# Layer norm in an eight-block transformer kernel: half of the normalised token tiles written by GpSimd instead of VectorE

**Trace summary.** One profiled execution on the slowest core, in us unless ns is written; L12 is line 12 of the kernel. 1 busy time (PEld: TensorE's weight loads), 2 busy tenths in 40 slices (PEclk: granted clock), 3 DMA queues, 4 the chain that ended last, 5 costly groups with the idle time before them and its releaser, 6 DMA issues. The chain is left out here.

```text
span 2960.1 us, 49226 instructions
## 1 busy us (share of the span) xinstructions
PE 2676.2 (90%) x16572; PEld 2171.2 (73%) x16572; DVE 1842.8 (62%) x3757; ACT 1361.7 (46%) x2852; POOL 451.7 (15%) x559
## 2 busy tenths in 40 slices
PE   6999999999998888889888987999898797999898
PEld 5988988988887666666666666888777685555677
DVE  6666666666665766666666665666634366555576
ACT  4454454554543355555554553333412134666333
POOL 1111011011010112220222111222100022111111
PEclk9999999999998999999999997999867598988899
DMA  1000000000001000000000000111100100000011
GB/s 56 15 4 18 14 4 18 14 4 18 0 1 31 26 10 4 9 5 9 8 5 9 0 1 28 48 48 43 32 4 4 50 0 15 2 2 2 23 33 33
DMA packets 31603, 47.77 MB, mean 16 GB/s; under 512 B 8180, under 2 KB 21924, under 8 KB 30372
## 3 DMA queue, kind: packets, MB, share of 16 engines
q1 hardware_dynamic: 31540, 46.95, 5.2%
HBM read 45.89 MB, written 1.05 MB: 16 GB/s over the span
## 5 line engine op out<-in xcount | busy, mean ns | idle before, releaser
L375 DVE TENSOR_REDUCE negmax<-PS 128x1 f32<-128x1024 f32 (+7 forms) x512 | 444.2, 872 | 448.4 <-PE PS L273 240.9
L347 ACT ACTIVATE probs<-PS,negmax 128x1024 f32<-128x1024 f32 (+7 forms) x512 | 427.1, 836 | 166.9 <-DVE negmax L375 162.4
L288 PE MATMUL PS<-ident,probs 128*128 128x128 f32 x2752 | 399.3, 278 | 15.2 <-ACT PT L355 10.2
L288 PEld LDWEIGHTS PS<-ident,probs 128*128 128x128 f32 x2752 | 308.2, 143 | 43.3 <-ACT PT L355 15.9
L162 PE MATMUL PS<-XTH,WH 128*128 128x512 f32 (+1 forms) x688 | 278.3, 404 | 19.0 <-DVE QTL L689 11.2
L271 PE MATMUL PS<-KRH,QS 128*128 128x512 f32 (+2 forms) x640 | 258.1, 403 | 19.7 <-DVE KRL L701 14.2
L162 PE MATMUL PS<-XTL,WH 128*128 128x512 f32 (+1 forms) x688 | 275.1, 400 | 0.0
L162 PE MATMUL PS<-XTH,WL 128*128 128x512 f32 (+1 forms) x688 | 274.6, 399 | 0.0
L355 ACT ACTIVATE PTH<-PS 128x512 fp32r<-128x512 f32 x256 | 139.1, 596 | 248.3 <-PE PS L288 248.3
L271 PE MATMUL PS<-KRL,QS 128*128 128x512 f32 (+2 forms) x640 | 230.6, 365 | 0.0
L355 ACT ACTIVATE PT<-PS 128x512 f32<-128x512 f32 (+2 forms) x288 | 151.2, 525 | 152.5 <-PE PS L288 152.4
(11 more groups left out here) (236 smaller groups left out, 6207.5 us busy)
## 6 DMA issues: line engine op xcount, KB each, us to landing
raw<-f_wgu SPq DMA_DIRECT2D x34, 256.0 KB
raw<-a_w SPq DMA_DIRECT2D x8, 1024.0 KB, 4.7
raw<-f_wgu SPq DMA_DIRECT2D x28, 176.0 KB
rawo<-a_wo SPq DMA_DIRECT2D x17, 256.0 KB, 2.6
rawd<-f_wd SPq DMA_DIRECT2D x34, 128.0 KB
raw<-a_w SPq DMA_DIRECT2D x8, 384.0 KB, 3.0
WE<-f_w SPq DMA_DIRECT2D x1, 3072.0 KB, 12.8
rawd<-f_wd SPq DMA_DIRECT2D x28, 88.0 KB
```

The lines of the kernel that those rows point to most:

```text
L288: mm = nc.tensor.transpose(c.PS[:, T_BANK + m % 2, b * P:(b + 1) * P], c.probs[:, n % RING, (4 * j + b) * P:(4 * j + b + 1) * P], c.ident[ ...
L347: nc.scalar.activation(c.probs[:, n % RING, 0:p.keys[n]], unit_scores(c, p, n), ACT.Exp, bias=c.negmax[:, n % RING:n % RING + 1], accum_ou ...
L375: nc.vector.tensor_reduce(c.negmax[:, n % RING:n % RING + 1], unit_scores(c, p, n), AX.X, ALU.max, negate=True).then_inc(s.max, 1)
```

**Starting point.**

| | before |
|---|---|
| time, median of 3 runs | 2965.67 us |
| the three runs | 2965.67, 2956.69, 2967.77 us |
| span of the profiled execution (its own time is not listed apart) | 2960.1 us |
| PE matmul busy | 2676.2 us, 90% |
| DVE busy | 1842.8 us, 62% |
| ACT busy | 1361.7 us, 46% |
| POOL busy | 451.7 us, 15% |

**Computes.**

```python
def _layernorm(x, axis=-1, eps=1e-05):
    m = jnp.mean(x, axis=axis, keepdims=True)
    v = jnp.var(x, axis=axis, keepdims=True)
    return (x - m) / jnp.sqrt(v + eps)
...
x = x + _L0_attn_ref(_layernorm(x, axis=-1), ...)
x = x + _L0_ffn_ref(_layernorm(x, axis=-1), ...)
... the same for layers 1, 2 and 3
```

**Change tried.** POOL writes the odd tiles of XN and DVE the even ones. POOL does so before its first weight remainders in each block. PE waits for two of each engine's tiles before the first transposes and for four of each before the second. The second use of the transposes in block a2, whose input is written by DVE alone, keeps its wait.

```diff
-LN_SEMS = "stats aggr var std rstd xn xt xth xtl"
+LN_SEMS = "stats aggr var std rstd xn xp xt xth xtl"
@@ ln_vector
     dve.wait_ge(s.rstd, 1)
-    for t in range(NT):
+    for t in range(0, NT, 2):
         nc.vector.tensor_scalar(c.XN[:, t, :], c.X[:, t, :], c.mv[:, t, 0:1], c.rstd[:, t:t + 1],
                                 ALU.subtract, ALU.mult).then_inc(s.xn, 1)
+
+
+def ln_pool(pool, nc, c, s):
+
+    pool.wait_ge(s.rstd, 1)
+    for t in range(1, NT, 2):
+        nc.gpsimd.tensor_scalar(c.XN[:, t, :], c.X[:, t, :], c.mv[:, t, 0:1], c.rstd[:, t:t + 1],
+                                ALU.subtract, ALU.mult).then_inc(s.xp, 1)
@@ xt_tensor
-def xt_tensor(pe, nc, c, s):
+def xt_tensor(pe, nc, c, s, alone=False):
 
     for q in range(2):
-        pe.wait_ge(s.xn, 4 * (q + 1))
+        if alone:
+            pe.wait_ge(s.xn, 4 * (q + 1))
+        else:
+            pe.wait_ge(s.xn, 2 * (q + 1))
+            pe.wait_ge(s.xp, 2 * (q + 1))
@@ rot_attention (blocks a0, a1), gpsimd
+            ln_pool(pool, nc, c, s)
             for n in range(WPARTS):
                 split_low(n, n + 1)
@@ linear_attention, tensor
-            xt_tensor(pe, nc, c, o2)
+            xt_tensor(pe, nc, c, o2, alone=True)
```

**Estimate beforehand.** PE is busy 90% of the span, so only eight short waits at the layer norm could change. Gains of 2.2 us in a0 and 1.3 in a1, others likeliest 0, gave -3.5 us: 2962 us, range 2953 to 2970.

**Effect.** Change in run time: +0.30%.

The kernel became slightly slower: 2972.08 us at the median of 20 runs (2961.26 to 2979.73) against 2962.44 us of the kernel before (20 runs, 2951.08 to 2967.77). The ratio is 1.0030, 95% interval 1.0021 to 1.0039: 6.2 to 11.6 us were lost, 8.9 us by the ratio and 9.6 us between the two medians. The profiled execution spans 2967.7 us against 2960.1. PE's busy time is the same (2675.2 us against 2676.2), DVE's fell from 1842.8 to 1830.0 us, and POOL's rose from 451.7 to 491.6 us.

A forecast was written before the change was run, and what follows sets the result against it.

The forecast's parts named there:

- POOL's two-input operation on 128x256 takes 0.73 us; I take that as the upper estimate for its tile: At the norm's tiles: POOL's tile costs at most 0.73 us, so a block loses up to 0.2 us.
- the likeliest 0: Blocks other than a0 and a1: their changes sum to between +1 and -3 us, most likely 0.
- DVE gets one tile in per POOL operation: Blocks a0 and a1: beside POOL's WL operations of 2.43 us, eight DVE tiles take 6.73 and 4.14 us.
- The clear gain is elsewhere: Blocks a0 and a1: XN tiles before WL spare DVE's tiles the long WL operations, 2.2 and 1.3 us less.
- In f0 nothing follows: Block f0: no effect, since the chain there waits for the weights' DMA until 937.25.
- f1 probably likewise: Block f1: probably no effect either, as in f0, where the chain waits for the weights' DMA.
- The other side, 2974 us: Strongest slower case: POOL's tile about 1.3 us, DVE held, second transposes wait; five blocks lose 2 us each, about 2974 us.

**Why the prediction was wrong.**

**The outcome and its cause.** Forecast were 2962 us, 3.5 us less than before; the kernel took 2972.08 us against 2962.44 us of the kernel before, a ratio of 1.0030 (1.0021 to 1.0039), about 8.9 us more. The cause is the price of the normalising instruction on GpSimd: 1.28 us for a tile of 128x256 where VectorE needs 0.41. TensorE's first transposes wait for two such tiles and start 2.88 us after rstd instead of 1.48; the second ones wait again and start after 5.28 us instead of 3.24; and in the blocks f1, a2, a3 and f3 the first projection comes 1.9 to 2.1 us later. The eight stretches from rstd to the first projection sum to 98.41 us against 89.48, 8.9 us more. With the same split, waits and order but a GpSimd instruction of 0.65 us for the tile (a subtraction alone, in the two-tensor form) the sum is 85.56 us and the kernel took 0.9969 of the time before (0.9958 to 0.9981).

**The step that failed: "POOL's two-input operation on 128x256 takes 0.73 us; I take that as the upper estimate for its tile".** POOL is GpSimd, and from this bound followed at most 0.2 us lost in a block. It was no upper bound. With the form varied block by block in one kernel the same shape cost 0.44 us as a copy, 0.65 as a subtraction of two tensors, 0.86 as one multiply by a constant, 1.08 with two constants and 1.27 as in the change. The number of tensor inputs does not order these prices. The Trainium skill, GPSIMD Engine Reference, section 4.1 "Engine selection", calls one-input operations on GpSimd "roughly line-rate"; the copy bears that out (0.44 us against 0.41 for VectorE's TENSOR_SCALAR on a tile), TENSOR_SCALAR does not, at two to three times that. In the forecast's sum, the six blocks behind the likeliest 0 lost 8.7 us, and a0 and a1 together lost 0.3 us where 3.5 were to be won. The forecast started from 2965.67 us, the median of three runs, where 20 runs give 2962.44; that is why 2962 us looks nearer to the measured time than the step was.

**"DVE gets one tile in per POOL operation" (VectorE finishes one tile for each GpSimd operation): right for one kind of operation, wrong for the one that was added.** While GpSimd runs TENSOR_TENSOR, a VectorE tile does not finish before it: in a0 before, two tiles took 2.44 and 2.43 us beside operations of 2.43 us, and with the subtracting form of GpSimd each VectorE tile took 0.70 us at the median, about as long as GpSimd's 0.66. Beside TENSOR_SCALAR the four VectorE tiles took 1.61 us together, though GpSimd's lasted 5.03 us, and with all eight on VectorE they took 3.45 us against 2.67 undisturbed. VectorE's tiles in the changed kernel's block a3, then in all blocks with the subtracting form on GpSimd (ns: shortest, median, longest):
```profile
L123 DVE TENSOR_SCALAR XN<-X,mv,rstd x4: 403/443/564, 2454.8 to 2456.0; 128x256 f32<-128x256 f32 x4
```
```profile
L123 DVE TENSOR_SCALAR XN<-X,mv,rstd x32: 696/699/806, 14.5 to 2754.5; 128x256 f32<-128x256 f32 x32
```
The Trainium skill, SBUF — State Buffer, section "Who interferes with whom", describes "an exclusive lock" on a port pair that VectorE and GpSimd share. The traces agree for TENSOR_TENSOR; for TENSOR_SCALAR they show VectorE tiles of 0.40 to 0.57 us beside GpSimd's of 1.2 to 1.4 us, so there it was not held for the whole instruction.

**"The clear gain is elsewhere", 2.2 us in a0 and 1.3 us in a1, since VectorE's tiles no longer meet GpSimd's long weight remainders there: the mechanism was right, the size followed from the wrong price.** With GpSimd's weight remainders put behind VectorE's tiles in a0 and a1, and nothing else changed in the kernel before, the eight tiles take 2.68 us in either block instead of 6.73 and 4.14, and it takes 2.6 and 1.2 us less to the first projection. In the change a0 gained only 0.34 us, since four tiles of 1.26 us in place of 0.73 put the end of the weight remainders back to 23.8 us, and a1 lost 0.6 us.

**"In f0 nothing follows", and "f1 probably likewise", since their chains wait for the weights' DMA: it held for neither.** f0 lost 0.4 us. f1 lost 1.9: before, its last XTL ended 6.7 us after rstd, only 0.2 us above the 6.5 us of a3 and f3, so the DMA hid next to nothing. In the change it ends 8.6 us after rstd, and the residual addition behind it starts later by the same 1.9 us.

**The other side, 2974 us, was nearly the right description.** It was named as the strongest way to end slower: a tile of about 1.3 us, VectorE held for as long, the second transposes waiting too, five blocks losing 2 us each. Measured are 1.28 us, waits of 0.5 us at the second group in most blocks, and 1.9 to 2.1 us in four blocks; VectorE was not held. The mistake was to leave it outside a range that ended at 2970 us: no row of the kernel before showed TENSOR_SCALAR on GpSimd, so nothing in the profile spoke against that price.

**What stays open.** The stretches at the norms explain the loss of the change, but not all of what the variants did: with two tiles of eight on GpSimd the runs were 5.0 to 12.7 us faster than before where the stretches account for 3.5, with the tile of 0.65 us 5.6 to 12.4 against 3.9, and with all eight tiles on VectorE and GpSimd's four written to a spare buffer 3.3 to 12.7 us slower against 2.6. Outside the stretches the profiles differ most in a3's attention, by the granted clock: the rows below are of TensorE between a3's first projection and f3's norm, first before, then with two tiles of eight on GpSimd (columns: stretch, length, busy with count, granted clock as a share of full speed, DMA share, GB/s).
```profile
2457.80:2763.80 306.00, 274.11 (x2112) 0.90 0.01 2
```
```profile
2455.20:2752.60 297.40, 265.49 (x2112) 0.94 0.01 2
```
The same 2112 products take 8.6 us less at a higher clock, and over the seven kernels' profiles this stretch lies between 297 and 310 us. In part that varies from one execution to the next of one kernel: in 27 runs of the kernel before the mean granted clock goes from 0.928 to 0.938, a run at 0.928 took 2966.2 us and the one at 0.938 took 2951.7. The averages differ as well, 0.935 over the 12 runs with two tiles of eight on GpSimd and 0.934 over the 12 with the tile of 0.65 us, against 0.932 before. That goes with their extra gain; whether the kernels' timing at the norm shifts the clock was not tried. With GpSimd's tiles in a spare buffer the average is 0.932 as before, so the clock does not tell that extra loss; in its profile the parts of a2 and a3 behind the norm are 1.7 and 1.6 us longer than before.

**What to carry to other kernels.**

Before work is moved to GpSimd, get the price of that very instruction form there, or treat it as unknown and widen the range: a row of another form, even one with more inputs, is no bound. Compare it then with the gate: a shared step ends when the slower engine has its part, so with tiles of 1.3 and 0.4 us an even split starts the consumer later than no split (2.88 against 1.48 us here), and one tile in four for GpSimd was the share at which both engines end together. Look also at what the helping engine did next; in a3 GpSimd's weight remainders, late behind its tiles, would have kept the 2 us even if the tiles had not been waited for.

**What the runs showed of the hardware.**

- On GpSimd, for 128x256 float32: copy 0.44 us, TENSOR_TENSOR with a broadcast operand 0.65, with two full operands 0.73, TENSOR_SCALAR 0.86 to 1.27. TENSOR_SCALAR on 128x512 took 2.21 us against 1.27 on 128x256, so most of its price goes by the element and about 0.3 us is fixed.
- VectorE's TENSOR_SCALAR from SBUF to SBUF is held by GpSimd's TENSOR_TENSOR for as long as that runs (2.44 us instead of 0.41), and little by GpSimd's TENSOR_SCALAR (0.40 to 0.64 us; eight tiles in 3.45 us instead of 2.67).
